# Large cross-attention: sums of exponentials spread over the rows by the transfer, inverted there by VectorE

## Chip, cores and metric

The kernel runs on one core of one Trainium2 chip. The time is device microseconds of an execution; lower is better. TensorE (PE), VectorE (DVE), ScalarE (ACT) and GpSimd (POOL) each take their instructions in order and meet through semaphores; SyncE (SP) issues the transfers.

## What is computed

A decoder of four layers on x (16 sequences, 100 tokens, 128 channels) with a context of 1444 rows of 64 channels for each sequence. The change concerns the cross-attention with 16 heads of 32 dimensions that layers 0 and 3 contain, from the normalised tokens `x` to the normalised context `y`:

```
q = einsum('bsc,hcd->bhsd', ln(x), wq)
k = einsum('btc,hcd->bhtd', ln(y), wk)
v = einsum('btc,hcd->bhtd', ln(y), wv)
a = softmax(einsum('bhsd,bhtd->bhst', q, k) * D ** -0.5, axis=-1)
o = einsum('bhst,bhtd->bhsd', a, v)      # heads joined
x_out = x + o @ li1_w + li1_b
```

## The kernel before

The program is a row of stages, one after the other. Two of them are built by `cross_mha_stage`, one in layer 0 and one in layer 3. It takes the 16 sequences in turn. A sequence is worked in two halves f of 8 heads: the 128 partitions hold two groups s of heads, 64 rows each, and the 400 columns four heads a of 100 tokens (`GROUP = 4 * T`). The products of the weights are folded beforehand, so a head attends to the 64 context channels themselves. The 1444 keys are 12 chunks of 128, taken two in a step d = 0 to 5.

On TensorE a step is: `scoresT` for two chunks (scores, keys on the partitions), `attend` for the two chunks of the step before (exponentials times context), and, at three places among them, "extra" work for the half that comes next: `scores` (the same scores in half precision, to find each row's maximum) and jobs that make the next sequence's q and keys. ScalarE takes the exponentials. VectorE reduces each pair of `scores` to maxima; TensorE writes the next pair into the same two banks only when they are read (`s_read`). `PLACES` says at which step and place a pair stands; the half f=1 has 12 pairs ahead, f=0 has 9.

The first context channel is replaced by a constant (`ONE`), so rows 0 and 64 of `attended` hold the sums of the exponentials of the heads. When a half is done, this follows in the next half's first steps: ScalarE copies `attended` to `oT` (`copy_attended`); SP moves the two rows of sums to a tile of 8 rows, one for each head (`load_sums`, L1443); VectorE inverts them (`invert`, L1553, at d = 1); TensorE spreads the inverses over the 128 rows by four matmuls with a table of ones and zeros (`spread`, L1715, at d = 2); VectorE multiplies (`weigh`, L1557). With both halves weighed, TensorE projects (`project`, L1721, in f=0 of the next sequence at d = 3) and VectorE adds (`add_output`). At the end of the stage the last half does the same with nothing beside it.

The order on each engine is written out in the `body` of its block; pairs of sequences run in a loop.

Of the kernel before, what the change touches and what calls it, by code (L numbers as in the profile page):

```python
# [1296 lines left out]
def pack_cross_mha(w, pre):  # L1297
# [4 lines left out]
    spread_of = np.zeros((2, 4, 4, 2, C_CTX), np.float32)  # L1302
    for s in range(2):
        for a in range(4):
            spread_of[s, a, a, s] = 1.0
    return [("spread_of_fourth", spread_of.reshape(8, 4 * 128)), ("wq_by_dim", by_dim("wq")), ("wk_by_dim", by_dim("wk")), ("wv_by_dim", by_dim("wv")),
# [4 lines left out]
def cross_mha_stage(core, name, packed):  # L1311
# [31 lines left out]
    with Stage(core, name, NB) as st:  # L1343
# [24 lines left out]
        sums = st.sb("sums_by_head", [UNIT_HEADS, T])  # L1368
        inv = st.sb("sums_inv", [UNIT_HEADS, T])
# [14 lines left out]
        o_copied, sums_loaded, inv_ready = sem("o_copied", 2), sem("sums_loaded", 32), sem("inv_ready", 2)  # L1384
        spread_made, weighed = sem("inv_spread_made", 2), sem("attended_weighed", 2)
# [35 lines left out]
        def _(sp):  # L1421
# [19 lines left out]
            def load_sums(b, f):  # L1441
                sp.wait_ge(o_copied.sem, o_copied.at(b, f))
                sp.dma_start(sums[:, :], oT[0:128:64, :].rearrange("s (h t) -> s h t", h=4)).then_inc(sums_loaded.sem, 16)  # L1443
# [67 lines left out]
        def _(dve):  # L1511
# [39 lines left out]
            def invert(b, f):  # L1551
                dve.wait_ge(sums_loaded.sem, sums_loaded.at(b, 16 * f + 15))
                nc.vector.reciprocal(inv[:, :], sums[:, :]).then_inc(inv_ready.sem, 1)  # L1553

            def weigh(b, f):
                dve.wait_ge(spread_made.sem, spread_made.at(b, f))
                nc.vector.tensor_tensor(onT[:, f, :, :].rearrange("p a t -> p (a t)"), oT[:, :], m_ps[:, 0:GROUP], ALU.mult).then_inc(weighed.sem, 1)  # L1557
# [39 lines left out]
            def body(b, i, after, more):  # L1597
                for f in range(2):
# [9 lines left out]
                    for d in range(STEPS):  # L1608
                        if go and d == TURN_STEP:
                            take_maxima(ahead, g)  # L1610
                        maxima(d, 0)
                        maxima(d, 1)
# [7 lines left out]
                        if finish and d == 1:  # L1620
                            invert(of, 1 - f)
                        if finish and d == 2:
                            weigh(of, 1 - f)
                        if f == 0 and after and d == 3:
                            add_output(b - 1)
                        maxima(d, 2)
                        if go and d == TURN_STEP - 1:
                            join_maxima(ahead, g)

            turns(body)(dve)  # L1630
            invert(NB - 1, 1)
# [4 lines left out]
        def _(pe):  # L1636
            w.wait(pe)
            wq, wo = (w(n).rearrange("d (g c) -> d g c", g=4) for n in ("wq_by_dim", "wo_by_dim"))
            spread_of = w("spread_of_fourth").rearrange("p (a c) -> p a c", a=4)
# [72 lines left out]
            def spread(b, f):  # L1712
# [1866 lines left out]
```

## Time and profile before

| what | value |
|---|---|
| median of 3 runs | 5374.41 us (5373.99 to 5390.36) |
| the profiled execution | 5376.96 us, span 5374.9 us |
| mean granted TensorE clock | 0.843 |
| TensorE busy | 4231.9 us (79%) |
| VectorE busy | 2987.1 us (56%) |
| ScalarE, GpSimd busy | 1658.1 and 948.7 us |

The two cross-attention stages lie from about 659 to 1507 us and from about 4288 to 5150 us of the span. A line number such as L1715 is a line of the kernel; a row in order of time gives start, duration, engine, line, operation, result and operands, how many, and in brackets the idle time before it and what ended it.

### The profile page before, as it was taken

How to read it: one execution, taken by the hardware profiler on the slowest of the kernel's cores; microseconds unless marked ns; L12 is line 12 of the kernel's file. 1: busy time of each engine (PE TensorE's matmuls, PEld its weight loads, DVE VectorE, ACT ScalarE, POOL GpSimd, SP SyncE). 2: the span in 40 equal slices, each digit the busy share in tenths (PEclk: the TensorE clock that was granted, in tenths of full speed). 3: DMA queues.
4: the chain of work that ended last, by engine and by line, in shares of the span. 5: the costliest groups of instructions: out<-in, count | busy, mean ns of one | idle time of the engine just before them, and what ended most of it. 6: DMA issues, size and time to landing. Idle time of an engine off the chain costs nothing. (4 is left out here: it accounts for less than half of the span.)

```text
span 5374.9 us, 76003 instructions
## 1 busy us (share of the span) xinstructions
PE 4231.9 (79%) x25756; PEld 2306.2 (43%) x25756; DVE 2987.1 (56%) x7280; ACT 1658.1 (31%) x2395; POOL 948.7 (18%) x805
## 2 busy tenths in 40 slices
PE   5677699999977449999967777883567699999962
PEld 2234444444455223444456556442234444444431
DVE  5676566666545336656646544336466566565636
ACT  0034144444422004555521210231134144444420
POOL 2245222222100011111111100000035222222100
PEclk8788699999987558999976787785688699999975
DMA  1000000000000110000000000210000000000000
GB/s 36 0 6 1 22 7 9 6 9 6 3 22 0 13 13 10 10 11 10 7 19 0 3 2 0 47 47 1 15 8 1 21 8 7 8 7 8 3 7 6
DMA packets 112819, 56.06 MB, mean 10 GB/s; under 512 B 102686, under 2 KB 108254, under 8 KB 111710
## 3 DMA queue, kind: packets, MB, share of 16 engines
q1 hardware_dynamic: 112606, 53.38, 4.1%
q8 instruction: 115, 1.88, 0.1%
q14 instruction: 98, 0.80, 0.0%
HBM read 50.85 MB, written 1.98 MB: 10 GB/s over the span
## 5 line engine op out<-in xcount | busy, mean ns | idle before, releaser
L1539 DVE TENSOR_REDUCE L_cross_score_max_parts<-L_cross_scores 128x1 f32<-128x512 f32 (+1 forms) x1344 | 814.7, 652 | 520.8 <-PE L_cross_scores L1685 512.6
L1798 ACT ACTIVATE L_cross_expsT<-L_cross_scoresT 128x800 f32<-128x800 f32 x768 | 608.2, 835 | 721.6 <-PE L_cross_scoresT L1700 721.4
L1700 PE MATMUL L_cross_scoresT<-L_cross_q,L_cross_keys 64*128 64x400 f32 x3072 | 617.7, 511 | 21.8 <-DMA L_cross_q<-L_cross_max_by_tile 21.8
L1709 PE MATMUL L_cross_attended<-L_cross_expsT,L_cross_z 128*64 128x400 f32 x3072 | 601.0, 512 | 0.0
L2051 DVE TENSOR_REDUCE L_cross_score_max_parts<-L_cross_scores 128x1 f32<-128x512 f32 (+1 forms) x624 | 391.2, 654 | 244.4 <-PE L_cross_scores L2152 241.3
L1685 PE MATMUL L_cross_scores<-L_cross_keys_half,L_cross_q_half 64*128 64x512 f16 (+1 forms) x1344 | 339.6, 379 | 35.4 <-DVE L_cross_score_max_parts L1539 27.1
L2285 ACT ACTIVATE L_cross_expsT<-L_cross_scoresT 128x800 f32<-128x800 f32 x352 | 275.5, 834 | 297.8 <-PE L_cross_scoresT L2167 297.8
L1700 PEld LDWEIGHTS L_cross_scoresT<-L_cross_q,L_cross_keys 64*128 64x128 f32 x3072 | 285.5, 190 | 162.5 <-issue 48.8
L1709 PEld LDWEIGHTS L_cross_attended<-L_cross_expsT,L_cross_z 128*64 128x64 f32 x3072 | 186.4, 136 | 225.4 <-issue 185.0
L1685 PEld LDWEIGHTS L_cross_scores<-L_cross_keys_half,L_cross_q_half 64*128 64x128 f16 x1344 | 92.0, 93 | 442.5 <-DVE L_cross_score_max_parts L1539 307.6
L2152 PE MATMUL L_cross_scores<-L_cross_keys_half,L_cross_q_half 128*128 128x512 f16 (+1 forms) x624 | 219.6, 392 | 4.4 <-DVE L_cross_score_max_parts L2051 3.7
L2164 PE MATMUL L_cross_scoresT<-L_cross_q,L_cross_keys 32*128 32x400 f32 x1536 | 185.2, 552 | 29.3 <-DMA L_cross_max_row<-L_cross_max_flat 12.3
L174 POOL TENSOR_TENSOR L_cross_x_norm_rstd<-L_cross_x_norm_var_eps,_cross_x_norm_minus_half 100x1 f32<-100x1 f32 x48 | 26.6, 554 | 939.2 <-DVE L_cross_x_norm_var_eps L147 939.2
L2177 PE MATMUL L_cross_attended<-L_cross_expsT,L_cross_v 128*17 128x200 f32 x2816 | 154.1, 337 | 0.0
L2152 PEld LDWEIGHTS L_cross_scores<-L_cross_keys_half,L_cross_q_half 128*128 128x128 f16 x624 | 54.3, 97 | 201.4 <-DVE L_cross_score_max_parts L2051 165.9
L1497 POOL TENSOR_TENSOR L_cross_q_half<-L_cross_q,const 128x400 f16<-128x400 f32 x64 | 54.5, 854 | 402.3 <-ACT L_cross_q L1789 402.3
L771 POOL TENSOR_TENSOR L_self_probs<-L_self_probs,const 100x800 f32<-100x800 f32 x64 | 120.9, 1889 | 9.1
L1499 POOL TENSOR_TENSOR L_cross_keys_half<-L_cross_keys,const 128x512 f16<-128x512 f32 x96 | 99.8, 1041 | 115.3 <-ACT L_cross_keys L1791 115.3
L769 POOL TENSOR_TENSOR L_self_probs<-L_self_probs,L_self_prob_inv 100x800 f32<-100x800 f32 x64 | 97.6, 1525 | 126.4 <-DVE L_self_prob_inv L818 126.4
L913 PE MATMUL L_self_scores<-L_self_keys,L_self_xT 128*100 128x400 f32 x256 | 104.9, 535 | 1.1 <-ACT L_self_keys L969 1.1
L3420 PE MATMUL L_bits_bank<-const,L_bits_h 100*128 100x100 f32 x128 | 25.5, 380 | 100.1 <-DVE L_bits_h L3326 100.0
L2164 PEld LDWEIGHTS L_cross_scoresT<-L_cross_q,L_cross_keys 32*128 32x128 f32 x1536 | 60.8, 184 | 91.2 <-issue 48.0
(630 smaller groups left out, 7392.2 us busy)
## 6 DMA issues: line engine op xcount, KB each, us to landing
L_cross_ctx<-ctx_rows SPq DMA_DIRECT2D x48, 352.0 KB
L_cross_ctxT<-ctx_cols SPq DMA_DIRECT2D x32, 361.0 KB, 4.0
weights<-L_self_weights_in SPq DMA_DIRECT2D x2, 1218.0 KB, 6.0
weights<-L_experts_weights_in SPq DMA_DIRECT2D x1, 2306.5 KB, 8.1
weights<-L_cross_weights_in SPq DMA_DIRECT2D x2, 1153.0 KB, 5.0
weights<-L_experts_weights_in SPq DMA_DIRECT2D x1, 2199.0 KB, 8.4
weights<-L_rwkv_weights_in SPq DMA_DIRECT2D x1, 1700.5 KB, 14.0
weights<-L_mlp_weights_in SPq DMA_DIRECT2D x2, 707.0 KB, 4.1
```

What stands on the lines that cost most here:

```text
L771: nc.gpsimd.tensor_tensor(p[b][:, :, :], p[b][:, :, :], mask, ALU.mult).then_inc(probs_ready.sem, 1)
L913: last = nc.tensor.matmul(s_ps[N % 2][0:T, b, 0:4 * T], xT[g % 2][:, 0, tokens(n // 2)], keys[g % 2][:, h:h + 4, tokens(n // 2)], start=Tr ...
L1539: nc.vector.tensor_reduce(top3[:, at, k:k + 1], s_ps[s][:, 0:width], AX.X, ALU.max).then_inc(s_read.sem, 1)
L1685: nc.tensor.matmul(s_ps[s][:, 0:width], q16[i][on, tile_cut(tile)], keys16[i][on, PIECES[k]], start=True, stop=True).then_inc(s_made.sem, 1)
L1700: last = nc.tensor.matmul(t_ps[n % 2][:, s, 0:GROUP], keys[i][on, c * 128:(c + 1) * 128], q[i][on, f * GROUP:(f + 1) * GROUP], start=True, ...
L1709: last = nc.tensor.matmul(o_ps[64 * s:64 * s + 64, 0:GROUP], z[i][:, c, 0, :], p[n % 4][:, s, :], start=(c == 0), stop=(c == STEPS_UNIT - 1))
L1798: nc.scalar.activation(p[n % 4][:, :, :], t_ps[n % 2][:, :, 0:GROUP], ACT.Exp, scale=scale).then_inc(exp_done.sem, 1)
L2051: nc.vector.tensor_reduce(top3[:, t, k:k + 1], s_ps[j % 2][:, 0:width], AX.X, ALU.max).then_inc(s_read.sem, 1)
L2152: nc.tensor.matmul(s_ps[j % 2][:, 0:width], queries, keys16[i % 2][:, CUTS[k]], start=True, stop=True).then_inc(s_made.sem, 1)
L2164: nc.tensor.matmul(t_ps[:, r, 0:BLOCK], keys[i % 3][lane(r), n * 128:(n + 1) * 128], q[i % 3][lane(r), :, :].rearrange("p a t -> p (a t)") ...
L2177: last = nc.tensor.matmul(o_ps[32 * r:32 * r + PAIR_ROWS, two], v[i % 3][:, n, 2 * r + t, :], exps(i, n)[:, r, two], start=(n == 0 and t = ...
L2285: last = nc.scalar.activation(dst[0:m, 2 * half:2 * half + 2, :], t_ps[0:m, 2 * half:2 * half + 2, 0:BLOCK], ACT.Exp, scale=scale)
```

## The change

The sums are no longer moved to 8 rows. The transfer reads each of the two rows 64 times and fills 128 rows of 400 columns. VectorE inverts there, 100 columns at a time in four instructions placed at four points of steps 1 and 2, and `weigh` multiplies by the result in SBUF. The spread on TensorE, its table and two semaphores are gone; the wait for the next sequence's last job, which stood ahead of the spread, stands ahead of `project`.

```diff
-        sums = st.sb("sums_by_head", [UNIT_HEADS, T])
-        inv = st.sb("sums_inv", [UNIT_HEADS, T])
+        sums = st.sb("sums_on_all_rows", [128, GROUP])
+        inv = st.sb("sums_inv", [128, GROUP])
...
             def load_sums(b, f):
                 sp.wait_ge(o_copied.sem, o_copied.at(b, f))
-                sp.dma_start(sums[:, :], oT[0:128:64, :].rearrange("s (h t) -> s h t", h=4)).then_inc(sums_loaded.sem, 16)
+                sp.dma_start(sums[:, :], oT[0:128:64, :].unsqueeze(1).to_broadcast([2, 64, GROUP])).then_inc(sums_loaded.sem, 16)
...
-            def invert(b, f):
-                dve.wait_ge(sums_loaded.sem, sums_loaded.at(b, 16 * f + 15))
-                nc.vector.reciprocal(inv[:, :], sums[:, :]).then_inc(inv_ready.sem, 1)
+            def invert(b, f, a):
+                if a == 0:
+                    dve.wait_ge(sums_loaded.sem, sums_loaded.at(b, 16 * f + 15))
+                nc.vector.reciprocal(inv[:, a * T:(a + 1) * T], sums[:, a * T:(a + 1) * T])
 
             def weigh(b, f):
-                dve.wait_ge(spread_made.sem, spread_made.at(b, f))
-                nc.vector.tensor_tensor(onT[:, f, :, :].rearrange("p a t -> p (a t)"), oT[:, :], m_ps[:, 0:GROUP], ALU.mult).then_inc(weighed.sem, 1)
+                dve.drain()
+                nc.vector.tensor_tensor(onT[:, f, :, :].rearrange("p a t -> p (a t)"), oT[:, :], inv[:, :], ALU.mult).then_inc(weighed.sem, 1)
...
                         maxima(d, 0)
+                        if finish and d == 2:
+                            invert(of, 1 - f, 2)
                         maxima(d, 1)
...
                         if finish and d == 1:
-                            invert(of, 1 - f)
+                            invert(of, 1 - f, 0)
                         if finish and d == 2:
+                            invert(of, 1 - f, 3)
                             weigh(of, 1 - f)
...
                         maxima(d, 2)
+                        if finish and d == 1:
+                            invert(of, 1 - f, 1)
...
-            def spread(b, f):
-                pe.wait_ge(inv_ready.sem, inv_ready.at(b, f))
-                for a in range(4):
-                    last = nc.tensor.matmul(m_ps[:, a * T:(a + 1) * T], spread_of[:, a, :], inv[:, :], start=True, stop=True)
-                last.then_inc(spread_made.sem, 1)
-
-            def project(b):
+            def project(b, more):
+                if more:
+                    pe.wait_ge(job_copied.sem, job_copied.at(b + 1, JOBS - 1))
                 pe.wait_ge(weighed.sem, weighed.at(b, 1))
...
-                        if finish and d == 2:
-                            if f == 1 and more:
-                                pe.wait_ge(job_copied.sem, job_copied.at(b + 1, JOBS - 1))
-                            spread(of, 1 - f)
                         if f == 0 and after and d == 3:
-                            project(b - 1)
+                            project(b - 1, True)
```

VectorE in the half f=1 of the first sequence, steps 1 to 4, before; the reductions are those of the pairs of scores, two to a pair, the multiply is `weigh`:

```order
L1539 TENSOR_REDUCE L_cross_score_max_parts<-L_cross_scores 128x1 x8
L1553 RECIPROCAL L_cross_sums_inv<-L_cross_sums_by_head 8x100
L1539 TENSOR_REDUCE L_cross_score_max_parts<-L_cross_scores 128x1 x4
L1557 TENSOR_TENSOR L_cross_onT<-L_cross_oT,L_cross_misc 128x400
L1539 TENSOR_REDUCE L_cross_score_max_parts<-L_cross_scores 128x1 x12
```

The same place of the changed kernel:

```order
L1535 TENSOR_REDUCE L_cross_score_max_parts<-L_cross_scores 128x1 x8
L1550 RECIPROCAL L_cross_sums_inv<-L_cross_sums_on_all_rows 128x100
L1535 TENSOR_REDUCE L_cross_score_max_parts<-L_cross_scores 128x1 x2
L1550 RECIPROCAL L_cross_sums_inv<-L_cross_sums_on_all_rows 128x100 x2
L1535 TENSOR_REDUCE L_cross_score_max_parts<-L_cross_scores 128x1 x2
L1550 RECIPROCAL L_cross_sums_inv<-L_cross_sums_on_all_rows 128x100
L1554 TENSOR_TENSOR L_cross_onT<-L_cross_oT,L_cross_sums_inv 128x400
L1535 TENSOR_REDUCE L_cross_score_max_parts<-L_cross_scores 128x1 x12
```

One reciprocal became four: the first where it stood, two between the next two pairs, one ahead of the multiply.

TensorE at the same place, before; the row of L1715 is the spread, L1685 a pair of `scores`, L1700 `scoresT`, L1709 `attend`:

```order
L1685 MATMUL L_cross_scores<-L_cross_keys_half,L_cross_q_half 128x512 x2
L1700 MATMUL L_cross_scoresT<-L_cross_q,L_cross_keys 128x400 x4
L1685 MATMUL L_cross_scores<-L_cross_keys_half,L_cross_q_half 128x512 x2
L1715 MATMUL L_cross_misc<-L_cross_sums_inv,weights 128x100 x4
L1709 MATMUL L_cross_attended<-L_cross_expsT,L_cross_z 64x400 x4
L1685 MATMUL L_cross_scores<-L_cross_keys_half,L_cross_q_half 128x512 x2
```

And of the changed kernel (lines 1687, 1702 and 1711 are the same three):

```order
L1687 MATMUL L_cross_scores<-L_cross_keys_half,L_cross_q_half 128x512 x2
L1702 MATMUL L_cross_scoresT<-L_cross_q,L_cross_keys 128x400 x4
L1687 MATMUL L_cross_scores<-L_cross_keys_half,L_cross_q_half 128x512 x2
L1711 MATMUL L_cross_attended<-L_cross_expsT,L_cross_z 64x400 x4
L1687 MATMUL L_cross_scores<-L_cross_keys_half,L_cross_q_half 128x512 x2
```

The four matmuls of the spread are gone; the work around them keeps its order.

## Rows read from the trace of the kernel before

**Rows 1.** Busy us by window: length, TensorE, its loads, VectorE, ScalarE, GpSimd, clock, DMA.

```profile
675.00:1497.00 822.00, 801.92 (x4631) 372.78 (x4627) 491.50 (x1180) 356.84 (x496) 173.56 (x145) 1.00 0.03 6
4304.00:5137.00 833.00, 804.27 (x4619) 373.03 (x4616) 492.79 (x1180) 356.12 (x496) 173.28 (x145) 1.00 0.03 7
```

**Rows 2.** Groups of VectorE instructions by line and shape.

```profile
L1553 DVE RECIPROCAL L_cross_sums_inv<-L_cross_sums_by_head 8x100 f32<-8x100 f32 x64 | 48.4, 757 | 40.9 <-DMA L_cross_sums_by_head<-L_cross_oT 40.9
...
L1557 DVE TENSOR_TENSOR L_cross_onT<-L_cross_oT,L_cross_misc 128x400 f32<-128x400 f32 x64 | 36.6, 571 | 10.0 <-PE L_cross_misc L1715 9.5
...
L818 DVE RECIPROCAL L_self_prob_inv<-L_self_prob_sum 100x8 f32<-100x8 f32 x64 | 13.0, 203 | 5.0 <-issue 0.4
...
L2063 DVE RECIPROCAL L_cross_sums_inv<-L_cross_sums_by_head 16x100 f32<-16x100 f32 x16 | 12.1, 757 | 3.3 <-DMA L_cross_sums_by_head<-L_cross_oT 3.3
```

**Rows 3.** TensorE in order of time, half f=0 of one sequence.

```profile
771.22 1.13 PE L1715 MATMUL L_cross_misc<-L_cross_sums_inv,weights 8*128 8x100 f32 x8
772.28 1.56 PE L1709 MATMUL L_cross_attended<-L_cross_expsT,L_cross_z 128*64 128x400 f32 x8
```

**Rows 4.** VectorE in order of time, the same half.

```profile
768.95 0.76 DVE L1553 RECIPROCAL L_cross_sums_inv<-L_cross_sums_by_head 8x100 f32<-8x100 f32 x1
769.64 1.21 DVE L1539 TENSOR_REDUCE L_cross_score_max_parts<-L_cross_scores 128x1 f32<-128x512 f32 x2
771.07 1.29 DVE L1539 TENSOR_REDUCE L_cross_score_max_parts<-L_cross_scores 128x1 f32<-128x512 f32 x2 [0.23 <-PE L_cross_scores L1685]
772.38 0.57 DVE L1557 TENSOR_TENSOR L_cross_onT<-L_cross_oT,L_cross_misc 128x400 f32<-128x400 f32 x1
774.20 1.29 DVE L1539 TENSOR_REDUCE L_cross_score_max_parts<-L_cross_scores 128x1 f32<-128x512 f32 x2 [1.24 <-PE L_cross_scores L1685]
```

**Rows 5.** VectorE in order of time, the half f=1 after it.

```profile
798.16 0.76 DVE L1553 RECIPROCAL L_cross_sums_inv<-L_cross_sums_by_head 8x100 f32<-8x100 f32 x1
799.12 1.29 DVE L1539 TENSOR_REDUCE L_cross_score_max_parts<-L_cross_scores 128x1 f32<-128x512 f32 x2 [0.20 <-PE L_cross_scores L1685]
800.68 1.29 DVE L1539 TENSOR_REDUCE L_cross_score_max_parts<-L_cross_scores 128x1 f32<-128x512 f32 x2 [0.27 <-PE L_cross_scores L1685]
...
803.76 3.67 DVE L1539 TENSOR_REDUCE L_cross_score_max_parts<-L_cross_scores 128x1 f32<-128x512 f32 x6 [1.24 <-PE L_cross_scores L1685]
```

**Rows 6.** The transfer queue in order of time, both halves.

```profile
766.21 0.54 SPq L1443 DMA_DIRECT2D L_cross_sums_by_head<-L_cross_oT  x1
...
794.63 0.53 SPq L1443 DMA_DIRECT2D L_cross_sums_by_head<-L_cross_oT  x1
```

**Rows 7.** All engines in order of time, end of the second stage.

```profile
5140.41 0.52 SPq L1443 DMA_DIRECT2D L_cross_sums_by_head<-L_cross_oT  x1
5142.00 0.77 DVE L1553 RECIPROCAL L_cross_sums_inv<-L_cross_sums_by_head 8x100 f32<-8x100 f32 x1 [13.50 <-DMA L_cross_sums_by_head<-L_cross_oT]
...
5144.89 0.57 DVE L1557 TENSOR_TENSOR L_cross_onT<-L_cross_oT,L_cross_misc 128x400 f32<-128x400 f32 x1 [2.12 <-PE L_cross_misc L1715]
```

**Rows 8.** DMA throughput in 40 slices of 795.8 to 795.9 us.

```profile
GB/s 0 0 160 0 0 160 0 0 0 0 0 0 160 0 160 0 0 0 160 0 0 160 0 0 0 0 160 0 0 160 0 0 0 0 2 0 0 2 0 0
```

**Rows 9.** DMA throughput in 40 slices of 658.65 to 658.75 us.

```profile
GB/s 0 0 0 205 0 0 0 205 0 0 0 0 205 0 0 0 205 0 0 0 0 205 0 0 0 0 205 0 0 0 0 205 0 0 0 2 0 0 0 0
```

**Rows 10.** TensorE in order of time, second stage, after an idle stretch.

```profile
4450.93 0.39 PE L1685 MATMUL L_cross_scores<-L_cross_keys_half,L_cross_q_half 64*128 64x512 f16 x1 [1.22 <-DVE L_cross_score_max_parts L1539]
...
4454.09 2.62 PE L1700 MATMUL L_cross_scoresT<-L_cross_q,L_cross_keys 64*128 64x400 f32 x8
...
4456.86 1.13 PE L1715 MATMUL L_cross_misc<-L_cross_sums_inv,weights 8*128 8x100 f32 x8
```

**Rows 11.** TensorE at the same place, four sequences later.

```profile
4669.43 0.39 PE L1685 MATMUL L_cross_scores<-L_cross_keys_half,L_cross_q_half 64*128 64x512 f16 x1 [1.04 <-DVE L_cross_score_max_parts L1539]
...
4672.06 1.51 PE L1700 MATMUL L_cross_scoresT<-L_cross_q,L_cross_keys 64*128 64x400 f32 x8
...
4673.92 1.13 PE L1715 MATMUL L_cross_misc<-L_cross_sums_inv,weights 8*128 8x100 f32 x8
```

More of the change, by code:

```diff
@@ L1301, in pack_cross_mha @@
     over_rows = lambda n: np.broadcast_to(w[p + n], (128, C_CTX))
-    spread_of = np.zeros((2, 4, 4, 2, C_CTX), np.float32)
-    for s in range(2):
-        for a in range(4):
-            spread_of[s, a, a, s] = 1.0
-    return [("spread_of_fourth", spread_of.reshape(8, 4 * 128)), ("wq_by_dim", by_dim("wq")), ("wk_by_dim", by_dim("wk")), ("wv_by_dim", by_dim("wv")),
+    return [("wq_by_dim", by_dim("wq")), ("wk_by_dim", by_dim("wk")), ("wv_by_dim", by_dim("wv")),
             ("wo_by_dim", w[p + "li1_w"].reshape(4, 128, C).transpose(1, 0, 2)), ("b_o", w[p + "li1_b"][None, :]),
@@ L1383, in cross_mha_stage @@
         top_ready, max_loaded = sem("max_ready", 2), sem("max_loaded", 32)
-        o_copied, sums_loaded, inv_ready = sem("o_copied", 2), sem("sums_loaded", 32), sem("inv_ready", 2)
-        spread_made, weighed = sem("inv_spread_made", 2), sem("attended_weighed", 2)
+        o_copied, sums_loaded = sem("o_copied", 2), sem("sums_loaded", 32)
+        weighed = sem("attended_weighed", 2)
         out_made, out_read = sem("out_made"), sem("out_read")
@@ L1630, in _ @@
             turns(body)(dve)
-            invert(NB - 1, 1)
+            for a in range(4):
+                invert(NB - 1, 1, a)
             weigh(NB - 1, 1)
@@ L1638, in _ @@
             wq, wo = (w(n).rearrange("d (g c) -> d g c", g=4) for n in ("wq_by_dim", "wo_by_dim"))
-            spread_of = w("spread_of_fourth").rearrange("p (a c) -> p a c", a=4)
             pe.wait_ge(weights_scaled.sem, weights_scaled.at(0))
@@ L1710, in attend @@
                 last.then_inc(av_made.sem, 1)
-            def spread(b, f):
-                pe.wait_ge(inv_ready.sem, inv_ready.at(b, f))
-                for a in range(4):
-                    last = nc.tensor.matmul(m_ps[:, a * T:(a + 1) * T], spread_of[:, a, :], inv[:, :], start=True, stop=True)
-                last.then_inc(spread_made.sem, 1)
-            def project(b):
+            def project(b, more):
+                if more:
+                    pe.wait_ge(job_copied.sem, job_copied.at(b + 1, JOBS - 1))
                 pe.wait_ge(weighed.sem, weighed.at(b, 1))
@@ L1737, in body @@
                     go = f == 0 or more
-                    of, finish = (b - 1, after) if f == 0 else (b, True)
                     def extra(d, place):
@@ L1776, in _ @@
             attend(NB - 1, 1, N - 1, True)
-            spread(NB - 1, 1)
-            project(NB - 1)
+            project(NB - 1, False)
         @block.scalar
```

## Prediction

> **What bounds the kernel now.** I read the busy times of two stretches first: they are the steady parts of the two large cross-attention stages, the only code that changes. TensorE is busy 801.9 of 822 us in the one and 804.3 of 833 us in the other, at the full granted clock, VectorE only 492 us in each [rows 1]. So a microsecond that TensorE gains or loses there is nearly a microsecond of the kernel, while VectorE looks as if it had 40% to spare.
>
> The second view takes that back. In order of time, the stretch around the inverted sums shows the two engines in step. TensorE may overwrite a score bank only when VectorE has reduced what was in it, so each pair of score matmuls on TensorE waits for the pair of reductions before it, 1.21 to 1.29 us. Between the reciprocal and the reduction that starts at 774.20, VectorE is idle for only 0.23 and 1.24 us [rows 4]; in the other half of a sequence for 0.20, 0.27 and 1.24 [rows 5]. The 1.24 is mostly the spread itself: its first matmul starts at 771.22, the next work at 772.28, so it holds TensorE for 1.06 us [rows 3]. VectorE's spare time lies elsewhere; just here there is little of it.
>
> The third view is the queue that carries the sums. The transfer is issued at 766.21 in one half and at 794.63 in the other [rows 6]; VectorE takes its result at 768.95 and 798.16 without a wait [rows 4, 5]. At the stage's end nothing covers it: from issue to the start of the reciprocal are 5142.00 - 5140.41 = 1.59 us [rows 7]. So it had about 1.15 and 1.95 us to spare.
>
> **What the change removes.** Four spread matmuls for each half: 1.06 us of TensorE, 64 times, 68 us if nothing took its place. The weights are 512 columns narrower; they are loaded a stage ahead, so nothing is late without them: 0. The wait for the last job's copy moves from the spread to `project`, which stands a half later; that copy is long done: 0.
>
> **What it adds on VectorE.** Three more reciprocals of 100 columns. The row of before has 8 partitions, another stage's has 16, and both take 757 ns [rows 2], so I take the same for 128. Back to back they step by 769.64 - 768.95 = 0.69 us [rows 4]: 3 x 0.69 = 2.07. `weigh` reads SBUF instead of PSUM; I leave it at its 571 ns [rows 2] and add 0.06 for its drain: an estimate, less than a tenth of a reciprocal; at nothing or at double it moves the sum by 4 us. Together 2.13 us. Into the same stretch fall the waits that can vanish, because the spread is gone and TensorE comes early: 0.23 + 1.24 = 1.47 us in the half f=0, and 0.20 + 0.27 + 1.24 = 1.71 in f=1. So VectorE ends the reduction that follows `weigh` 0.66 us later than now in f=0 and 0.42 in f=1, even when the sums are there in time. TensorE's next score pair waits for that reduction, and behind it in TensorE's queue stand `project` or the next score products, hence everything. The spread's 1.06 must not be taken off once more: it is inside the 1.24.
>
> **What it adds on the transfer.** This decides. Before, the 3.1 KB travel as eight packets of 400 bytes. In a window of 0.1 us (a slice is 2.5 ns) they arrive two and two, at slices 2 and 5, 12 and 14, 18 and 21, 26 and 29, with two small completion marks behind [rows 8]: two lanes, four packets each, (26 - 2) x 2.5 / 3 = 20 ns apart. The transfer of the maxima, whose slow dimension is also two rows, sends eight packets of 512 bytes over two lanes, slices 3 to 31 in six steps, 23.3 ns apart in a lane [rows 9]. The new transfer reads the same two rows, 64 times each, into 128 rows: 128 packets of 1600 bytes. I take it that the two rows still make two lanes, so 64 packets in each.
>
> The Trainium skill, page "DMA: Bandwidth & Descriptors", section "Why a DMA increments its semaphore by 16 and not by 1", says that the hardware queue uses the largest number of engines, up to 16, that divides the slowest dimension of both sides. By that rule 2 and 128 give two engines, as 2 and 8 did before, where the trace agrees with its two lanes [rows 8]; by it the sum below stands as it is, and sixteen engines with eight packets each would give the first rival.
>
> The price of a packet: 112 bytes more cost 3.3 ns, so 1200 more than 400 cost 35 and a packet of 1600 takes 55 ns; if time went in proportion to bytes from the 400-byte row it would be 80. I take 60, close to the line through the two rows, since a part of each 20 ns is not bytes. 64 x 60 ns = 3.84 us against 4 x 20 = 0.08: the sums land 3.76 us later, 5.35 us after their issue. That is 771.56 in f=0, 2.61 us after VectorE would start, and 799.98 in f=1, 1.82 after. VectorE is one queue: behind the waiting reciprocal stand reductions for which score banks are ready, and TensorE waits for them.
>
> **The sum.** f=0: 2.61 + 0.66 = 3.27 us a half. f=1: 1.82 + 0.42 = 2.24. There are 30 halves f=0 with an older half to finish (15 a stage). There are 30 halves f=1 in which TensorE has score work; in the last of each stage there is none, nobody waits, and the spread's 1.06 is a gain. 30 x 3.27 = 98; 30 x 2.24 = 67; -2. In the second stage VectorE already comes late to six f=0 halves, where TensorE idled 1.03 to 1.35 us [rows 10, 11]; there the new wait is partly paid, at 4450.93 for instance all but about 1.2 us of the 2.61: 6 x -1.4 = -8. Each stage's tail is bare: +3.76 + 2.13, less what lies between the end of the reciprocal and `weigh` now, 5144.89 - 5142.77 = 2.12: +3.77, twice 8. Sum +163 us.
>
> **The clock.** After 1.22 us of idling, TensorE's eight score products took 2.62 us instead of 1.51 (its lower level), and the way from that idle to the spread took 4456.86 - 4450.93 = 5.93 us [rows 10]; after an idle of 1.04 it took 4673.92 - 4669.43 = 4.49 [rows 11]. A fall costs 1.44 us. Two of the six such idles were followed by one. The new idles are longer, but a fall would mostly lie in the stretch where TensorE waits for VectorE anyway. I put 20 falls at half price: +14; the bounds are 0 and 60 x 1.44 = 86.
>
> The profiled execution took 5376.96 us around a span of 5374.9; plus 177 is 5554. The median of the runs is 2.55 us lower, so 5552 for it.
>
> **Bounds.** With 55 ns a packet the sums land 0.32 us earlier, 60 x 0.32 = 19 less, and without falls 33 less in all: 5519. With 80 ns they land 1.28 us later, +77, and with every fall +72: 5701. Sixteen lanes of eight packets at 60 ns land 0.4 us later than now, inside the spare time: the next case.
>
> **Rivals.**
> - *The sums are in time* (more than two lanes). For it: the destination has 128 rows. Against: two lanes for two rows [rows 8, 9]. Then only VectorE's excess is left: 30 x 0.66 + 30 x 0.42 - 2, about +30: 5405. Chance 0.11.
> - *The transfer is slower still, or the clock falls each time*: 64 reads of one row might go at the 400-byte rate. 5660 to 5710. Chance 0.10.
> - *Faster*: the inversion of 100 columns is cheaper on full rows than the 757 ns of the 8-row form, at `invert`, with the sums in time. Gain and loss cross where three of them fill the 1.47 us less 0.06, at 0.47 us each. At the pace of the 400-column multiply (571 / 4 = 143 ns) VectorE would be early by about 1 us and TensorE would keep nearly all of its 1.06: 5374 - 62 = 5312. Against: 8 and 100 columns cost 203 and 757 ns, 6 ns a column, and rows do not enter [rows 2]. Chance 0.06.
> - *No change*: in time, and VectorE's extra work hides in waits that I counted as lost; within 16 us of 5374. Chance 0.06.
>
> **How the numbers follow.** Two lanes with the wait, 5490 to 5660, has 0.67: 5552 us. The range must leave out no more than 2 in 10. From 5398 to 5680 it holds that case, the first rival and a little of the second, 0.8. I call 0.3% (16 us) what a measurement tells from no change. Faster 0.06, the same 0.06, slower 0.88.
>
> **What the profile would show.** The sums' transfer as 128 packets of 1600 bytes; 55 to 80 ns between packets of a lane; VectorE waiting at the first reciprocal for the transfer, near 2.6 us in f=0 and 1.8 in f=1, 60 times, and not before the other three; 256 reciprocals of about 757 ns; TensorE's score matmuls waiting for reductions, with 64 spreads less; its busy share in the two stages falling from 97% toward 85%, and some stretches at the lower clock. The prediction is wrong if VectorE finds the sums landed, or if the reciprocal on 128 rows has another price.

## The result, and the profile after

The changed kernel took 5552.05 us in the median of four runs (5539.3 to 5554.3), the kernel before 5376.02 in four beside it: ratio 1.0313, interval 1.0293 to 1.0333, so 168 us slower (158 to 179); the medians differ by 176. The profiled execution took 5554.24 us around a span of 5552.4.

Two groups of the page of after, VectorE's reciprocals and TensorE's score matmuls (busy us, mean ns of one, then the idle time ahead of them and what ended it):

```profile
L1550 DVE RECIPROCAL L_cross_sums_inv<-L_cross_sums_on_all_rows 128x100 f32<-128x100 f32 x256 | 187.7, 757 | 196.2 <-DMA L_cross_sums_on_all_rows<-L_cross_oT 196.2
L1687 PE MATMUL L_cross_scores<-L_cross_keys_half,L_cross_q_half 64*128 64x512 f16 (+1 forms) x1344 | 367.3, 391 | 176.3 <-DVE L_cross_score_max_parts L1535 172.3
```

VectorE now waits 196 us for the sums, where it waited 41 [rows 2], and TensorE's score matmuls wait 172 us for VectorE's maxima. The busy times of the two stages, which have become longer (columns as in [rows 1]):

```profile
675.00:1585.00 910.00, 813.65 (x4386) 354.01 (x4385) 548.76 (x1274) 358.02 (x498) 173.46 (x145) 0.97 0.04 13
4380.00:5310.00 930.00, 830.62 (x4444) 360.50 (x4445) 565.86 (x1325) 362.39 (x503) 180.78 (x150) 0.96 0.04 13
```

TensorE fell from 97% to 89% busy; VectorE is at 60%, idle on average and late in one place. VectorE in order of time at that place, f=0 and then f=1:

```profile
780.41 0.78 DVE L1550 RECIPROCAL L_cross_sums_inv<-L_cross_sums_on_all_rows 128x100 f32<-128x100 f32 x1 [2.86 <-DMA L_cross_sums_on_all_rows<-L_cross_oT]
781.11 1.22 DVE L1535 TENSOR_REDUCE L_cross_score_max_parts<-L_cross_scores 128x1 f32<-128x512 f32 x2
782.25 1.41 DVE L1550 RECIPROCAL L_cross_sums_inv<-L_cross_sums_on_all_rows 128x100 f32<-128x100 f32 x2
783.57 1.22 DVE L1535 TENSOR_REDUCE L_cross_score_max_parts<-L_cross_scores 128x1 f32<-128x512 f32 x2
784.70 0.77 DVE L1550 RECIPROCAL L_cross_sums_inv<-L_cross_sums_on_all_rows 128x100 f32<-128x100 f32 x1
785.54 0.58 DVE L1554 TENSOR_TENSOR L_cross_onT<-L_cross_oT,L_cross_sums_inv 128x400 f32<-128x400 f32 x1
...
812.26 0.78 DVE L1550 RECIPROCAL L_cross_sums_inv<-L_cross_sums_on_all_rows 128x100 f32<-128x100 f32 x1 [2.06 <-DMA L_cross_sums_on_all_rows<-L_cross_oT]
```

Only the first reciprocal waits, 2.86 us and 2.06; before there was no wait [rows 4, 5]. All the gaps between the reductions of [rows 4] are filled. The queue of transfers:

```profile
774.73 0.55 SPq L1439 DMA_DIRECT2D L_cross_sums_on_all_rows<-L_cross_oT  x1
...
806.59 0.54 SPq L1439 DMA_DIRECT2D L_cross_sums_on_all_rows<-L_cross_oT  x1
```

From issue to the reciprocal are 780.41 - 774.73 = 5.68 us and 812.26 - 806.59 = 5.67. TensorE in the same half f=0:

```profile
777.84 1.51 PE L1702 MATMUL L_cross_scoresT<-L_cross_q,L_cross_keys 64*128 64x400 f32 x8
781.79 0.39 PE L1687 MATMUL L_cross_scores<-L_cross_keys_half,L_cross_q_half 64*128 64x512 f16 x1 [2.45 <-DVE L_cross_score_max_parts L1535]
...
785.04 2.63 PE L1702 MATMUL L_cross_scoresT<-L_cross_q,L_cross_keys 64*128 64x400 f32 x8
```

It idles 2.45 us for the reduction that stands behind the waiting reciprocal, and 3 us later the same eight products take 2.63 us instead of 1.51: the lower clock level. The stage's bare tail: issue at 5314.49, `weigh` at 5322.91, 8.42 us where it was 5144.89 - 5140.41 = 4.48 [rows 7].

```profile
5314.49 0.52 SPq L1439 DMA_DIRECT2D L_cross_sums_on_all_rows<-L_cross_oT  x1
5320.15 2.69 DVE L1550 RECIPROCAL L_cross_sums_inv<-L_cross_sums_on_all_rows 128x100 f32<-128x100 f32 x4 [13.20 <-DMA L_cross_sums_on_all_rows<-L_cross_oT]
5322.91 0.57 DVE L1554 TENSOR_TENSOR L_cross_onT<-L_cross_oT,L_cross_sums_inv 128x400 f32<-128x400 f32 x1
```

### The profile page after: what moved, and what is told of

It is laid out like the page before. It is cut to its first block and busy times, and to the rows that moved or that the text cites. A ratio compares the mean times of both kernels' runs of the same rounds, so it can differ in the third digit from the quotient of the medians.

```text
span 5552.4 us, 75134 instructions
## 1 busy us (share of the span) xinstructions
PE 4253.6 (77%) x25244; PEld 2265.8 (41%) x25244; DVE 3103.9 (56%) x7472; ACT 1658.4 (30%) x2395; POOL 949.0 (17%) x805
## 5 line engine op out<-in xcount | busy, mean ns | idle before, releaser
L1702 PE MATMUL L_cross_scoresT<-L_cross_q,L_cross_keys 64*128 64x400 f32 x3072 | 635.5, 521 | 21.3 <-DMA L_cross_q<-L_cross_max_by_tile 21.3
L1711 PE MATMUL L_cross_attended<-L_cross_expsT,L_cross_z 128*64 128x400 f32 x3072 | 637.6, 539 | 0.0
L1687 PE MATMUL L_cross_scores<-L_cross_keys_half,L_cross_q_half 64*128 64x512 f16 (+1 forms) x1344 | 367.3, 391 | 176.3 <-DVE L_cross_score_max_parts L1535 172.3
L1550 DVE RECIPROCAL L_cross_sums_inv<-L_cross_sums_on_all_rows 128x100 f32<-128x100 f32 x256 | 187.7, 757 | 196.2 <-DMA L_cross_sums_on_all_rows<-L_cross_oT 196.2
```

The lines of the kernel that those rows point to most:

```text
L1550: nc.vector.reciprocal(inv[:, a * T:(a + 1) * T], sums[:, a * T:(a + 1) * T])
L1687: nc.tensor.matmul(s_ps[s][:, 0:width], q16[i][on, tile_cut(tile)], keys16[i][on, PIECES[k]], start=True, stop=True).then_inc(s_made.sem, 1)
L1702: last = nc.tensor.matmul(t_ps[n % 2][:, s, 0:GROUP], keys[i][on, c * 128:(c + 1) * 128], q[i][on, f * GROUP:(f + 1) * GROUP], start=True, ...
L1711: last = nc.tensor.matmul(o_ps[64 * s:64 * s + 64, 0:GROUP], z[i][:, c, 0, :], p[n % 4][:, s, :], start=(c == 0), stop=(c == STEPS_UNIT - 1))
```

## The experiments

All edits but the last are to the changed kernel; ratios are to the kernel before, run beside them. The cuts leave out the semaphore counts, tile shapes and waits that had to change with an edit. A lane is one of the 16 DMA engines, as far as it takes part in a transfer.

**Sixteen lanes.**

```diff
-                sp.dma_start(sums[:, :], oT[0:128:64, :].unsqueeze(1).to_broadcast([2, 64, GROUP])).then_inc(sums_loaded.sem, 16)
+                for s in range(2):
+                    sp.dma_start(sums[64 * s:64 * s + 64, :], oT[64 * s:64 * s + 1, :].unsqueeze(1).to_broadcast([1, 64, GROUP])).then_inc(sums_loaded.sem, 16)
```

> The changed kernel, with the sums sent as two transfers (one for each of the two rows of oT), each of which repeats its row 64 times as its slow dimension, so that 64 packets can go over sixteen lanes instead of two. Nothing else differs; VectorE still makes four reciprocals. Theory (the two-lane transfer lands about 4 us late and VectorE's queue waits for it): the wait at the first reciprocal goes from 2.9 and 2.1 us to under 0.5, the lower clock level goes with it, and only the excess of VectorE's work stays: 5405 us (5390 to 5420). Rival, VectorE's three more reciprocals carry the loss: 5500 us or more, with little change. Rival, the lane count does not follow the slow dimension: 5552.

Measured 5635.04 us, ratio 1.0478 (1.0452 to 1.0504): slower than with two lanes. DMA in 40 slices of 0.1 us, share of 16 engines in tenths and throughput, first in the changed kernel (775 to 779 us), then in this one (780 to 784):

```profile
DMA  0000000001010110101111010111101011110101
GB/s 0 0 0 0 0 0 0 0 0 64 32 64 32 64 64 32 64 32 64 48 48 64 32 64 32 64 48 48 64 32 64 32 64 48 48 64 32 64 32 64
```

```profile
DMA  3499989990955999095095595599063247937698
GB/s 32 32 48 48 48 32 32 32 64 0 32 16 16 32 32 32 0 80 16 0 48 16 16 48 16 16 32 64 0 32 16 80 64 128 112 96 96 48 64 48
```

The lanes are all busy, and move no more. The packet records say the same: 128 packets of 1600 bytes in both, 67 ns each in the changed kernel and 4.08 us from the first start to the last end, up to 839 ns each here and 5.63 us in the median of the 64. But the edit changed a second thing: each row now has a transfer of its own, and the lanes come to the second row only when they are done with their share of the first. The first completion mark comes 2.98 us after the first packet, when 45 packets have ended (medians). Until then only the first row is read, by sixteen lanes together at 27 GB/s (slices 11 to 30 of the second view); behind it the rate rises to as much as 128. So the row that is read sets the rate there, not the lanes, and by these rates the 1.55 us that are lost go with reading the rows one after the other. One transfer of both rows over sixteen lanes was not run. The first reciprocal waits 3.03 and 3.50 us. With only one reciprocal beside it (the next edit), the sixteen lanes gave:

> Both of the two edits before: two transfers over sixteen lanes each, and one reciprocal of 100 columns (three quarters of the inversion left out). Theory: neither wait nor excess is left and TensorE keeps the 1.06 us of the spread, 64 times: 5312 us (5300 to 5330), faster than the kernel before the change. Rival, removing the spread brings nothing because VectorE sets the pace of this stretch anyway: 5376. Rival, the clock falls without a wait as well: 5340 or more.

Measured 5620.42 us, 1.0448 (1.0428 to 1.0467): missed for the same reason. More lanes on one row don't help, so something else paces the transfer.

**One reciprocal instead of four.**

```diff
-                nc.vector.reciprocal(inv[:, a * T:(a + 1) * T], sums[:, a * T:(a + 1) * T])
+                if a == 0:
+                    nc.vector.reciprocal(inv[:, 0:T], sums[:, 0:T])
```

> The changed kernel with the two-lane transfer as it is, but one reciprocal of 100 columns instead of four, and the multiply using its 100 columns for all four heads: it leaves out three quarters of the inversion, so the heads are weighed with the sums of the first of each four. Theory: three reciprocals of 0.69 us lie on the path behind the wait, except where TensorE's own pace then sets the end, and the wait stays at 2.9 and 2.1 us: f=0 late by 2.86 + 0.06 - 1.47 = 1.45, f=1 by 2.06 + 0.06 - 1.71 = 0.41, some 20 us for the clock: 5435 us (5415 to 5455). Rival, the reciprocals carry the loss: 5376 or less. Rival, the transfer alone carries it: 5520 or more.

Measured 5485.32 us, 1.0190 (1.0167 to 1.0213): missed, 50 us too low. I had let the waits of VectorE that vanish absorb the transfer's wait. But TensorE idles as long as ever ahead of the pair of scores, and behind the idle its own work is the bound:

```profile
778.81 0.39 PE L1688 MATMUL L_cross_scores<-L_cross_keys_half,L_cross_q_half 64*128 64x512 f16 x1 [2.45 <-DVE L_cross_score_max_parts L1535]
...
783.30 1.99 PE L1720 MATMUL L_cross_misc<-L_cross_wvo,L_cross_onT 128*100 128x128 f32 x16
```

**Rows of their own.**

```diff
-                sp.dma_start(sums[:, :], oT[0:128:64, :].unsqueeze(1).to_broadcast([2, 64, GROUP])).then_inc(sums_loaded.sem, 16)
+                sp.dma_start(sums[:, :], oT[:, :]).then_inc(sums_loaded.sem, 16)
```

> The transfer copies each of the 128 rows of attended to the same row (128 packets of 1600 bytes, each from a row of its own) instead of two rows 64 times; each row then inverts its own values, so the division by the sums is left out of the computation; the four reciprocals stay. Theory A, repeated reads of one row are the limit (67 ns a packet with one lane on a row, 815 ns with eight lanes on it): with rows of their own the 16 lanes work side by side, 8 packets each at about 70 ns, the sums land about 2.1 us after the issue, VectorE doesn't wait at the first reciprocal, and only VectorE's excess of 0.66 and 0.42 us a half is left: 5405 us (5390 to 5430), TensorE's wait at the pair behind the reciprocals about 0.7 us or less. Theory B, the rows written or the number of packets limit: the transfer still takes 4 to 5.5 us, the wait stays at 2.9 to 3.5 us, and the time at 5540 to 5640.

(The 815 ns in this text belong to sixteen lanes on one row, not to eight.)

Measured 5397.21 us, 1.0022 (1.0009 to 1.0035). The same view of it, 766 to 770 us:

```profile
DMA  0000000000000000000089999400000000000000
GB/s 0 0 0 0 0 0 0 0 0 0 0 0 0 0 0 0 0 0 0 16 320 384 384 400 368 160 16 0 0 0 0 0 0 0 0 0 0 0 0 0
```

The same 128 packets into the same 128 rows, 67 ns each, 0.68 us for all. So the destination, the count and the size of the packets don't pace the transfer. Beside the kernel of sixteen lanes, what differs is the rows that are read (and that one transfer reads them). VectorE finds the values landed, and what its own excess is worth stands bare:

```profile
769.55 0.77 DVE L1550 RECIPROCAL L_cross_sums_inv<-L_cross_sums_on_all_rows 128x100 f32<-128x100 f32 x1
...
775.17 2.47 DVE L1535 TENSOR_REDUCE L_cross_score_max_parts<-L_cross_scores 128x1 f32<-128x512 f32 x4
```

From the start of the reciprocal to the end of the pair behind `weigh` are 775.17 + 1.22 - 769.55 = 6.84 us, against 774.20 + 1.29 - 768.95 = 6.54 before [rows 4]: 0.30 a half.

> As the kernel with rows of their own, and with one reciprocal of 100 columns instead of four, used for all four heads (three quarters of the inversion are left out too). Theory A: the transfer is in time and VectorE has no excess, so the 1.06 us of the spread is gained in nearly every half: 62 x 1.06 = 66 us, about 5312 (5300 to 5330). Together with the kernel of one reciprocal on the late transfer (5485), the changed kernel (5552) and the kernel with rows of their own this gives the wait's price with and without the three reciprocals. Theory B, the transfer stays late: 5470 to 5560.

Measured 5319.72 us, 0.9881 (0.9864 to 0.9898), as theory A had it. The four kernels make a square of ratios:

| | four reciprocals | one |
|---|---|---|
| sums late | 1.0313 | 1.0190 |
| in time | 1.0022 | 0.9881 |

The wait costs 2.9 to 3.1%, three reciprocals 1.2 to 1.4%, and the spread's going gives 1.2% back.

**Two lanes on rows of their own.**

```diff
-                sp.dma_start(sums[:, :], oT[0:128:64, :].unsqueeze(1).to_broadcast([2, 64, GROUP])).then_inc(sums_loaded.sem, 16)
+                for on in (slice(0, 122), slice(122, 128)):
+                    sp.dma_start(sums[on, :], oT[on, :]).then_inc(sums_loaded.sem, 16)
```

> As the kernel with rows of their own (the division by the sums is left out), but the transfer is cut in one of 122 rows and one of 6. By the rule of the lanes (the largest number up to 16 that divides the slowest dimension) 122 = 2 x 61 goes on two lanes, 61 packets each, and 6 on six. Theory A, a lane's pace of about 65 ns for a packet of 1600 bytes is the limit of two lanes, whichever rows they read: 61 x 65 ns = 4.0 us, VectorE waits at the first reciprocal about 2.9 us in f=0 and 2.0 in f=1, and the time is the changed kernel's: ratio 1.026 to 1.034, about 5545 us. Theory B, in the changed kernel too it was the two rows read 64 times that set the pace: with rows of their own two lanes are quick (the pace of the 512-byte packets before, 23 ns, or less), the sums are nearly in time, ratio 1.000 to 1.012. If all 16 lanes are seen busy, the rule of the lanes is wrong.

Measured 5631.63 us, 1.0453 (1.0438 to 1.0469). Two lanes on 122 different rows are slow too: 4.88 us for the 128 packets, most of them at 67 ns. That is theory A in kind: sixteen lanes on one row at a time are slow, and two lanes on many rows are slow; the quick transfer needs many lanes and many rows. In the changed kernel, with one lane on each row, the two limits (67 ns a packet for a lane, 27 GB/s for a row) lie too close together to be told apart. The size was missed: the two issues take 1.40 us, and the first reciprocal starts 785.90 - 779.23 = 6.67 us after the first, 1 us later than in the changed kernel; 60 x 1 us gives 5612, and I don't know where the other 20 us are from.

```profile
779.23 1.40 SPq L1440 DMA_DIRECT2D L_cross_sums_on_all_rows<-L_cross_oT  x2
```

```profile
785.90 0.78 DVE L1551 RECIPROCAL L_cross_sums_inv<-L_cross_sums_on_all_rows 128x100 f32<-128x100 f32 x1 [2.56 <-DMA L_cross_sums_on_all_rows<-L_cross_oT]
```

**Neighbouring rows, and rows four apart.** Two kernels; the second has a step of 4 (`oT[64 * s:64 * s + 16:4, :]`).

```diff
-                sp.dma_start(sums[:, :], oT[0:128:64, :].unsqueeze(1).to_broadcast([2, 64, GROUP])).then_inc(sums_loaded.sem, 16)
+                for s in range(2):
+                    sp.dma_start(sums[64 * s:64 * s + 64, :], oT[64 * s:64 * s + 4:1, :].unsqueeze(1).to_broadcast([4, 16, GROUP])).then_inc(sums_loaded.sem, 16)
```

> The transfer in two instructions, each of which reads four rows that lie next to each other (0 to 3, and 64 to 67) 16 times each and fills the same 128 rows: 128 packets of 1600 bytes on four lanes, and no row is read by more than one lane of an instruction. The values are those of other rows than the sums (the division by the sums is left out in three rows of four). Theory A, what limits is one row read by many lanes (sixteen lanes on two rows: 815 ns a packet, 5.6 us): four lanes with a row each keep their 64 ns, 32 packets a lane take 2.1 us, VectorE waits about 1.3 us in f=0 and 0.5 in f=1, and with 5397 us for the sums in time that is 5397 + 30 x 1.8 = 5450, ratio 1.008 to 1.018. Theory B, what limits is the place where neighbouring rows lie: the four rows share the 18 to 25 GB/s that one row gave, the packets stretch to about 260 ns, the transfer takes 4 to 5.7 us, and the time is as with sixteen lanes on two rows, ratio 1.028 to 1.050. The Trainium skill, page SBUF - State Buffer, section Door 1: The DMA port swizzle, puts rows 0 to 3 behind one port of 27 GB/s; by it theory B holds here.

> As the kernel with four neighbouring rows in each instruction, but the rows are four apart (0, 4, 8, 12 and 64, 68, 72, 76); lanes, packets, destination and repeats are the same, and the same part of the division is left out. Both theories expect the short transfer here, 32 packets a lane in 2.1 us, and a ratio of 1.008 to 1.018; if only this one of the two kernels has it, neighbouring rows share a limit (theory B); if both have it, the limit belongs to the single row (theory A); if neither has it, it is the repeated reading as such, whatever the rows. By the Trainium skill, page SBUF - State Buffer, section Door 1: The DMA port swizzle, these rows lie behind eight different ports.

(The 18 GB/s for one row in the first text is half the rate of two rows; with the rows read one after the other, one row gave the 27 GB/s above.)

Measured 5801.75 us, 1.0773 (1.0747 to 1.0798), for neighbouring rows and 5453.51, 1.0131 (1.0107 to 1.0156), for rows four apart. The same lanes, packets and repeats; only the distance of the rows differs. DMA in slices of 0.1 us, neighbouring rows (790 to 794), then rows four apart (770 to 774):

```profile
GB/s 32 16 16 32 32 32 16 16 32 16 16 32 32 32 16 16 32 16 16 196 32 32 16 16 32 16 16 32 32 16 32 16 16 48 96 64 16 48 48 32
```

```profile
GB/s 0 0 48 112 96 112 96 96 112 80 64 48 48 64 48 64 112 96 112 80 112 96 96 128 80 48 0 0 0 0 0 0 0 0 0 0 0 0 0 0
```

Four lanes on neighbouring rows get about 25 GB/s together (median packet 235 ns, 7.87 us in all, worse than theory B's 5.7, since here too the second transfer comes behind the first, whose first completion mark stands at 4.11 us), on rows four apart 86 (67 ns, 2.38 us; 128 x 1600 bytes in that time). It is neither the single row nor the repeating: neighbouring rows share one limit.

**Fillers on TensorE.** Six products ahead of the waiting pair, then three:

```diff
+                        if f == 0 and after and d == 2:
+                            for j in range(6):
+                                nc.tensor.matmul(m_ps[:, 0:GROUP], core.identity, q[i][:, 0:GROUP], start=True, stop=True)
                         extra(d, 1)
```

> The changed kernel with six matmuls of 400 columns on TensorE ahead of the score pair that waits in f=0 at step 2; their result is never read. They take about 2.3 us, where TensorE idles 2.45 us, so they keep the engine busy during the wait. Theory (the falls to the lower clock cost little, since TensorE waits for VectorE in the slow stretch anyway): the falls of f=0 go, the time goes to 5535 us (5515 to 5552). Rival, the falls carry a large part of the loss, 1.44 us each in some 36 places and what follows from it: 5500 or less. If the falls come from the short idles behind the wait, the time stays at 5552.

Measured 5561.74 us, 1.0333 (1.0314 to 1.0353): inconclusive, since the six took 4.30 us, longer than the idle that they were to fill.

> The changed kernel with three extra score-sized products on TensorE (6 instructions of 0.36 us, 2.15 us together) ahead of the pair of scores that waits in f=0, step 2; they compute nothing that is used and lie inside the idle 2.45 us. It tests the price of the clock's falls alone. Six such products cut the falls from 31 to 8 but took 4.30 us, longer than the idle. Theory A, the falls lie where TensorE waits for VectorE anyway and cost at most half of 1.44 us: the falls drop below 12 in the two stages and the time by 0 to 20 us, to 5532 to 5552. Theory B, each fall costs its full 1.44 us: 31 x 1.44 = 45 us, 5507 or less. If the falls stay near 31, the run tells nothing of their price.

Measured 5549.28 us, 1.0308 (1.0291 to 1.0325). The three fit:

```profile
779.90 2.28 PE L1758 MATMUL L_cross_misc<-L_cross_q,const 128*128 128x400 f32 x6
782.42 0.39 PE L1687 MATMUL L_cross_scores<-L_cross_keys_half,L_cross_q_half 64*128 64x512 f16 x1 [0.24 <-DVE L_cross_score_max_parts L1535]
```

In the record of the granted clock the stretches at the lower level go from 134 in the changed kernel to 110 (103 in the kernel before). 24 falls fewer and 0.05% of time, which is within the intervals. These leave room for about 0.3%, 17 us or 0.7 us a fall: the full 1.44 us is ruled out, half of it only just. In the profiled executions the time from the first `weigh` of a stage to its last goes from 892.45 and 895.56 us in the changed kernel to 891.39 and 892.95, 3.7 us for the 24 falls, so in this place they cost little.

**Inverting late.** The transfer and the four reciprocals stay. `oT`, the sums and the inverses get a buffer for each half; VectorE takes them in steps 3 to 5 of the next sequence's f=0, and `project` and `add_output` follow in its f=1:

```diff
+                        if f == 0 and after and d == 4:
+                            invert(b - 1, 0, 1)
+                            invert(b - 1, 0, 2)
...
                         maxima(d, 2)
+                        if f == 0 and after and d == 3:
+                            invert(b - 1, 0, 0)
...
+                        if f == 0 and after and d == 4:
+                            invert(b - 1, 0, 3)
+                            weigh(b - 1, 0)
+                        if f == 0 and after and d == 5:
+                            for a in range(4):
+                                invert(b - 1, 1, a)
+                            weigh(b - 1, 1)
...
-                        if f == 0 and after and d == 3:
-                            project(b - 1, True)
+                        if f == 1 and after and d == 1:
+                            project(b - 1, more)
```

> The transfer with two lanes and all four reciprocals stay; only the place where their result is taken moves. oT, the sums and the inverses get a buffer for each half; the inversions and weigh of both halves stand in steps 3 to 5 of f=0 of the next sequence, project in step 1 of f=1 and the addition in step 2 of f=1. Theory A: what costs is that VectorE's queue is held at steps 1 and 2, not the transfer's 5.5 us nor the 2.07 us of reciprocals as such; with 15 us and more between issue and use nobody waits, VectorE has the room in those steps, and the spread's 1.06 us is gained: 5376 - 66 + 8 for the tails = about 5318 (5300 to 5350). Theory B, VectorE has no room there either (5.5 us are now in steps 3 to 5 of one half, beside four pairs of reductions): the score pairs of those steps wait instead, 16 x 2 sequences x 1 to 3 us, 5400 to 5480.

Measured 5315.19 us, 0.9878 (0.9857 to 0.9900): 1.2% faster than the kernel before, with nothing left out. VectorE there:

```profile
825.22 0.77 DVE L1551 RECIPROCAL L_cross_sums_inv<-L_cross_sums_on_all_rows 128x100 f32<-128x100 f32 x1
826.16 1.10 DVE L1536 TENSOR_REDUCE L_cross_score_max_parts<-L_cross_scores 128x1 f32<-128x420 f32 x2 [0.17 <-PE L_cross_scores L1694]
827.18 1.40 DVE L1551 RECIPROCAL L_cross_sums_inv<-L_cross_sums_on_all_rows 128x100 f32<-128x100 f32 x2
829.01 1.10 DVE L1536 TENSOR_REDUCE L_cross_score_max_parts<-L_cross_scores 128x1 f32<-128x420 f32 x2 [0.43 <-PE L_cross_scores L1694]
```

No reciprocal waits here (of 256 only four do, at the ends of the stages), and VectorE still waits for TensorE between them, not the other way round.

**The spread's work put back.** This edit is to the late kernel. Is that gain TensorE's time, or the room on VectorE?

```diff
+                for a in range(8):
+                    nc.tensor.matmul(m_ps[:, a % 4 * T:(a % 4 + 1) * T], core.identity[0:8, :], core.identity[0:8, 0:T], start=True, stop=True)
                 for j in range(UNIT_HEADS):
                     nc.tensor.matmul(m_ps[0:T, 0:C], onT[:, j // 4, j % 4, :], wvo[:, j, :], start=(j == 0), stop=False)
```

> The kernel whose inversions stand late, with eight extra matmuls of 8 rows by 100 columns, 128 out, ahead of project: as much TensorE work as the two spreads of a sequence had, with nothing computed from it that is used. Theory A, all that the late kernel gains over the kernel before is TensorE's time in the spread (64 x 1.06 = 68 us of the measured 1.2%, 65 us): the gain goes, the ratio comes back to 0.998 to 1.003, about 5380 us, and the eight matmuls take about 2.1 us together. Theory B, the gain comes from taking the reciprocal and weigh out of the crowded steps 1 and 2: at least half of it stays, ratio 0.994 or less.

Measured 5429.03 us, 1.0078 (1.0062 to 1.0093): the gain is gone, and more with it. `project` before this edit and after it, and the eight matmuls:

```profile
L1726 PE MATMUL L_cross_misc<-L_cross_wvo,L_cross_onT 128*100 128x128 f32 x512 | 67.2, 287 | 19.2 <-DVE L_cross_onT L1555 19.2
```

```profile
L1728 PE MATMUL L_cross_misc<-L_cross_wvo,L_cross_onT 128*100 128x128 f32 x512 | 101.7, 381 | 0.0
L1726 PE MATMUL L_cross_misc<-const 8*128 8x100 f32 x512 | 68.8, 286 | 19.2 <-DVE L_cross_onT L1555 19.2
```

68.8 us are the work put back; 101.7 - 67.2 = 34.5 are `project` at the lower level (the granted clock of its window is 0.56). The sum, 103, is near the 2.0% (108 us) between the two kernels. So theory A is right in kind, the gain is the spread's TensorE time, and its ratio was missed: less the 34.5 us it would be about 1.001, an estimate. The extra loss is a fall of the clock that I had not expected. There are 127 stretches at the lower level for 102 in the late kernel, so a fall cost about 1.4 us here, where `project` and the `attend` behind it wait for nothing.

## Why the prediction came out as it did, by its steps

**The mechanism held.** VectorE waits at the first reciprocal alone, TensorE waits behind it, the two lanes are there, the 757 ns hold on 128 rows. The total agrees with the forecast, 5552.05 for 5552 us, but that it agrees so closely is luck: inside it three terms were mis-sized and cancelled. (TensorE's busy share fell to 89%, less far than the 85% that I gave.)

- *The transfer's term was too small.* 60 ns a packet measured 63.5 (starts in one lane, 0, 0.063, 0.126 us), and 5.35 us from issue measured 5.68. The waits were 2.86 and 2.06 us for 2.61 and 1.82: 30 x 4.92 = 148 us for 133. With the two tails (3.94 each for 3.77) that is 156, which is what the square gives: 1.0313 - 1.0022 = 2.9%.
- *VectorE's excess was too large.* 0.66 and 0.42 us a half measured 0.30 and 0.28 (f=1: 805.08 + 1.22 - 799.13 = 7.17 us, against 6.89 in [rows 5]), since a pair of reductions that follows without a gap moves VectorE on by 1.14 us (781.11 to 782.25) and not by 1.21 to 1.29. 30 x 1.08 = 32 us became 17; in the kernel with rows of its own the first stage grew by 8.6 us from its first `weigh` to its last (806.06 to 814.70; 15 x 0.58 = 8.7), the second shrank by 4.8 (819.64 to 814.80), and the whole lost 12 (5 to 19).
- *The clock's term was too large.* I put 20 falls at half of 1.44 us, +14. There were 31 more. By the short filler's profile 24 of them cost 3.7 us, by its runs 17 at most, so the 31 cost about 5, an estimate: they lie where TensorE waits for VectorE anyway. The price of 1.44 us itself was right where nothing waits, as the spread's work put back shows.
- *The second stage's six waits, -8 us, held.* In the changed kernel the first stage grew from 806.06 to 892.45 us, measured in the same way, the second from 819.64 to 895.56 (one profiled execution each): 86.4 and 75.9, 10.5 less in the second. In the kernel with rows of its own the same difference is 13.4.

Together these make 156 + 17 + 5 - 10 - 2 = 166 us, against 168 measured (158 to 179). The 5 is the estimate above, and the -2 for the last halves was not measured by itself.

**The rival of sums in time failed in its working.** "Sixteen lanes of eight packets at 60 ns land 0.4 us later than now, inside the spare time" is wrong: sixteen lanes on one row at a time landed them later than two lanes did, since the row and not the lane was the limit. The result that I gave for sums in time, 5405 us, came true at 5397, but only when the rows read were others. I had asked how many lanes carry the packets, and not where they read. The rival of a still slower transfer didn't come: a packet took 63.5 ns, not the 80 of the 400-byte rate.

The Trainium skill, page "SBUF — State Buffer", section "Door 1: The DMA port swizzle", says that 16 ports serve the transfers, each shared by four neighbouring rows and the four rows 32 above, and that one gives about 27 GB/s. The runs agree: 27 GB/s for sixteen lanes on one row, about 25 for four lanes on rows 0 to 3, 86 for rows four apart, up to 400 for all rows. By that rule rows 0 and 64 lie behind two ports, and whatever the lanes the 204.8 KB need at least 204.8 / 54 = 3.8 us, an estimate from that figure of the Trainium skill; that the ports are the cause is what that page of the Trainium skill says, the runs show only that neighbours share a limit. The Trainium skill, page "DMA: Bandwidth & Descriptors", section "Rules for kernel authors", says to put a dimension whose size is a multiple of 16 outermost so that all 16 engines are used. In the kernel of sixteen lanes they were, and the transfer went from 4.08 to 5.63 us. As the rows were also read one after the other there, the measurement speaks against that rule in one point alone: on one row sixteen engines moved 27 GB/s, and one engine 25.

**The rival of a faster kernel** asked for reciprocals under 0.47 us; they took 0.72 to 0.78. The faster kernel exists all the same, in another way: the reciprocals stay as dear and stand where VectorE has room.

## What to carry to other kernels

Price a transfer within SBUF by the rows that it reads as well as by its lanes: one row read many times went at 25 GB/s with one lane and at 27 with sixteen, and the two transfers of the kernel of sixteen lanes read their rows one after the other. When work moves from a full engine to one that is half idle, look at which steps it lands in; here the same transfer and reciprocals cost 3.1% at steps 1 and 2 and gained 1.2% at steps 3 to 5. Of the 4.3 between them 2.9 are the wait for the transfer, which has landed by then, and 1.4 the three reciprocals, for which VectorE has room there. A total that agrees is no proof of its terms: the pieces were told apart only by leaving out one at a time.

## What the runs showed of the hardware that I had not expected

- Sixteen lanes on one row move 27 GB/s, one lane 25: packets of up to 839 ns for 67. With the two rows read one after the other, sixteen lanes take 5.63 us, two lanes on both rows at once 4.08.
- Four lanes on neighbouring rows, two instructions of 64 packets each, take 7.87 us, about 26 GB/s; on rows four apart 2.38.
- The clock fell without an idle stretch. Eight matmuls of 8 rows in a row kept TensorE busy all through their 1.95 us at full clock, and the next 3.65 us had 0.56. In the 5.30 us ahead it was busy for 4.98, and the late kernel, with the same work ahead but without the eight, has no fall there: its `project` takes 1.99 us, here 3.38 (length, TensorE, its loads, VectorE, ScalarE, GpSimd, clock, DMA):

```profile
795.30:797.25 1.95, 1.95 (x17) 1.85 (x16) 1.04 (x2) 0.42 (x1) 0.00 (x0) 1.00 0.13 51
797.25:800.90 3.65, 3.65 (x19) 3.38 (x18) 0.00 (x0) 0.00 (x0) 0.00 (x0) 0.56 0.03 10
```

Four such matmuls, the spread of the kernel before, were not followed by a fall: the `attend` behind it took its usual 1.56 us [rows 3].
